# A graph and mixture-of-experts layer: third expert layer with stationary weights summed in PSUM, and four smaller changes

### Which function is being tuned?

```python
# x: (3125, 256) float32; 53125 edges (src, dst), sorted by dst; D = 256, 8 experts
xn = _layernorm(x)
x = x + gnn(xn, src, dst) + mix(xn)       # gnn: a * xn + (1 - a) * (segment_sum(norm * (xn @ W.T)[src], dst) + b)
                                          # mix: linear attention, then an MLP with gelu, + b2 + xn
z = _layernorm(x)
w = softmax(z @ Wr + br)                  # one weight for each node and expert
h = relu(bn1(einsum('fd,edh->feh', z, W1) + b1))
h = relu(bn2(einsum('feh,ehk->fek', h, W2) + b2))
y = einsum('feh,ehd->fed', h, Wo) + bo
x = x + einsum('fed,fe->fd', y, w)
```

### What does the change do?

Layer 3 now holds the weights still (128 x 128) and streams 448 nodes; the results of all eight experts are summed in two PSUM banks. For that the router weight is multiplied in before, onto the output of layer 2 (`weigh`, on VectorE). The weights come transposed: they go to DRAM (`wt_d`) and each expert's row is loaded back, spread over all 128 partitions. The output bias is a matmul of three stacked parts at the start of each sum (`bias`). The finished sum is copied to SBUF, transposed back on TensorE, and added to the held residual in the next group. The gathers are written out in full and take their indices from the window itself. The one-hots are stored in pairs, so that each matmul of the count reads them without gaps. `base_d` is gone: x is copied to `xc_d` within DRAM, and the constant row and (1 + a) times the normalised x are added when a tile needs them. The stores of `self_d` stand behind the loads of the windows in SyncE's queue, and the copy to `xc_d` behind those. The lines that are cut after the first line of a removed block stand in the kernel above.

```diff
--- before.py
+++ after.py
...
-            for i in range(4):
...
+            sp.wait_ge(S["bo_hi"], 1)
+            sp.wait_ge(S["bo_lo"], 1)
+            for r, part in enumerate((0, 0, 1)):
+                sp.dma_start(bos[EXP * r:EXP * r + EXP, :].bitcast(f32), bo_h[:, part, :].bitcast(f32)).then_inc(S["bo_in"], 16)
+            for i in range(4):
+                sp.wait_ge(S["xn_ready"], 7 * i + 7)
+                sp.dma_start(self_d.rearrange("(t p) d -> p t d", p=P)[:, 7 * i:7 * i + 7, :],
+                             xn[:, 7 * i:7 * i + 7, :]).then_inc(S["own_out"], 16)
+            sp.dma_start(xc_d.rearrange("(a b) d -> a (b d)", a=64), x_d.rearrange("(a b) d -> a (b d)", a=64))\
+                .then_inc(S["xc_out"], 16)
...
+            def send_weights(g, last):
+                after(sp, "l2_mul", g * EXP)
+                after(sp, "wr_used", g)
+                sp.wait_ge(S["mt_lo"], mt_count(g, W_AT - last) + 1)
+                settle(sp)
+                sp.dma_start(wt_d.rearrange("k r n -> r k n"), wT[:, :, :]).then_inc(S["wt_out"], 16)
+                sp.wait_ge(S["wt_out"], g * 16 + 16)
+            def load_weight(g, e):
+                settle(sp)
+                sp.dma_start(wb[:, e % 2, :],
+                             wt_d[0:1, TG * e:TG * e + TG, :].rearrange("k t n -> k (t n)").to_broadcast([128, GN]))\
+                    .then_inc(S[f"wb_in{e % 2}"], 16)
+            def load_rows(g):
+                rows = wt_d.rearrange("k (e t) n -> (k e) (t n)", t=TG)
+                sp.dma_start(wb[0:2 * EXP, 1, :], rows[EXP:3 * EXP, :]).then_inc(S["wr_in"], 16)
+                sp.dma_start(wb[2 * EXP:3 * EXP, 1, :], rows[EXP:2 * EXP, :]).then_inc(S["wr_in"], 16)
+            def next_base(q, t):
+                sp.wait_ge(S["bs_used"], q * TG + (t + 1))
+                load_base(q * TG + (t + 2), t % 2)
+            def group(g, prepare, ahead):
+                q, last = g + 1, int(not prepare)
+                send_weights(g, last)
+                load_weight(g, 0)
+                load_rows(g)
+                if ahead:
+                    sp.wait_ge(S["g_ps"], g * 2 + 4)
+                    load_xg(g + 2)
+                if not isinstance(g, int) or g:
+                    store(g - 1)
+                sp.wait_ge(S["wr_used"], g + 1)
+                load_weight(g, 1)
+                for e in range(EXP - 2):
+                    if prepare and e in (1, 2, 4) and (ahead or e < 4):
+                        next_base(q, e // 2)
+                    sp.wait_ge(S["l2_mul"], g * EXP + (e + 1))
+                    load_weight(g, e + 2)
+                if ahead:
+                    next_base(q, 3)
...
-            bv = base_d.rearrange("(t p) d -> p t d", p=P)
...
+            def gather_unit(t, u):
                 for s in range(US):
                     pool.indirect_dma_start(
                         G[:, u, s, :], None, table_d,
-                        bass.IndirectOffsetOnAxis(ap=idx[:, k, u * US + s:u * US + s + 1], axis=0),
+                        bass.IndirectOffsetOnAxis(ap=win[:, t, u * US + s, 0:1], axis=0),
                     ).then_inc(S[f"gath{u}"], 16)
-            def tile_index(t, k):
+            def tile_gathers(t):
                 pool.wait_ge(S["win_in"], (t + 1) * 16)
-                pool.tensor_copy(idx[:, k:k + 1, :], win[:, ds(t, 1), :, 0]).then_inc(S["idx_ready"], 1)
...
+                for u in range(2):
+                    after(pool, "unit_done", t * 2 - 1 + u)
...
-            pool.wait_ge(S["base_out"], 64)
+            pool.wait_ge(S["xc_out"], 16)
             pool.wait_ge(S["flag_sb"], 1)
...
-            with pool.Fori(TG // 2, NT // 2 - 1) as i:
...
+            for t in range(TG, NT):
+                tile_gathers(t)
...
                 if l:
-                    after(act, "y_ps", m * TG)
+                    after(act, "l2_mul", m + 1)
+                    after(act, "l3_done", m)
+                else:
+                    after(act, name + "_act", m * 2 + 2)
...
+            def y_out(g):
+                act.wait_ge(S["l3_done"], (g + 1) * EXP)
+                if not isinstance(g, int) or g:
+                    act.wait_ge(S["mp_ps"], out_count(g - 1) + TG)
+                act.activation(ysb[:, 0, :], YP[0][:, 0:GN], ACT.Copy).then_inc(S["y_evac"], 1)
...
-            act.wait_ge(S["xn_ready"], NT)
...
-                dve.tensor_tensor(oneA[:, k, :, :], iotaA[:, :, :],
...
+                for one, iota, m, i in ((oneA, iotaA, CA, 0), (oneB, iotaB, CB, 1)):
+                    dve.tensor_tensor(one[:, k, :, :, :],
+                                      iota[:, :, :].rearrange("p (o m) h -> p o m h", o=1)
+                                      .to_broadcast([EP, CH // 2, m, 2]),
+                                      ab_f[:, i, ds(c * CH, CH)].rearrange("p (j o h) -> p j o h", o=1, h=2)
+                                      .to_broadcast([EP, CH // 2, m, 2]), ALU.is_equal).then_inc(S["one_ready"], 1)
...
+                dve.tensor_tensor(bs[:, t % 2, 0, :], bs[:, t % 2, 0, :], brow[:, :], ALU.add)\
+                    .then_inc(S["row_added"], 1)
...
-                dve.tensor_tensor(x1[:, t, :], mp_of(q, t), bs[:, t % 2, 0, :], ALU.add).then_inc(S["mp_free"], 1)
+                if t == 0:
+                    after(dve, "held", q)
+                dve.scalar_tensor_tensor(out=x1[:, t, :], in0=bs[:, t % 2, 1, :], scalar=apl[:, 0:1], in1=mp_of(q, t),
+                                         op0=ALU.mult, op1=ALU.add).then_inc(S["mp_free"], 1)
                 dve.wait_ge(S["mp_free"], q * 8 + (t + 1))
+                dve.wait_ge(S["row_added"], q * TG + (t + 1))
+                dve.tensor_tensor(x1[:, t, :], x1[:, t, :], bs[:, t % 2, 0, :], ALU.add).then_inc(S["bs_used"], 1)
+                dve.wait_ge(S["bs_used"], q * TG + (t + 1))
...
-            def add_bias(g, t):
...
+                after(dve, "wt_out", g * 16)
+                w = MT[0:EXP * TG, 0:P]
+                dve.tensor_copy(wT[:, 0, :], w)
+                dve.tensor_copy(wT[:, 1, :].bitcast(f32r), w).then_inc(S["wt_hi"], 1)
+                dve.wait_ge(S["wt_hi"], g + 1)
+                dve.tensor_tensor(wT[:, 2, :].bitcast(f32r), w, wT[:, 1, :], ALU.subtract).then_inc(S["mt_lo"], 1)
+            def y_out(g):
+                dve.wait_ge(S["l3_done"], (g + 1) * EXP)
+                if not isinstance(g, int) or g:
+                    dve.wait_ge(S["mp_ps"], out_count(g - 1) + TG)
+                dve.tensor_copy(ysb[:, 1, :], YP[1][:, 0:GN]).then_inc(S["y_evac"], 1)
+            def out_add(g, t):
+                dve.wait_ge(S["mp_ps"], out_count(g) + (t + 1))
+                if t == 0:
+                    dve.wait_ge(S["held"], g + 1)
+                dve.tensor_tensor(xb[:, t, :], out_of(g, t), xb[:, t, :], ALU.add).then_inc(S["mp_free"], 1)
+            def hold(g):
+                after(dve, "out_sent", g * 16)
+                dve.tensor_copy(xb[:, :, :], x1[:, :, :]).then_inc(S["held"], 1)
+            def weigh(g, e):
+                m = g * EXP + e
+                after(dve, "l2_act", m * 2 + 2)
+                dve.wait_ge(S[f"wb_in{e % 2}"], (g * (EXP // 2) + (e // 2 + 1)) * 16)
+                dve.tensor_tensor(t2[:, :, :], t2[:, :, :], bc_out(wb[:, e % 2, :], 2), ALU.mult)\
+                    .then_inc(S["l2_mul"], 1)
...
+                weigh(g, EXP - 1)
                 cut_low("l2", g, EXP - 1)
-                add_expert(g, EXP - 2)
...
-                a2 = oneA[:, k, :, :].rearrange("p a (h j) -> p (a h) j", h=2)
-                b2 = oneB[:, k, :, :].rearrange("p b (h j) -> p h b j", h=2)
                 for j in range(CH // 2):
-                    ins = pe.matmul(CNT[:2 * CA, 0:2 * CB], a2[:, :, j], b2[:, :, :, j],
+                    ins = pe.matmul(CNT[:2 * CA, 0:2 * CB], oneA[:, k, j, :, :].rearrange("p a h -> p (a h)"),
+                                    oneB[:, k, j, :, :].rearrange("p b h -> p (b h)"),
...
-                for t in range(TG):
...
+                for c in range(2):
+                    w, out = slice(128 * c, 128 * c + 128), YP[c][:, 0:GN]
                     for k in range(2):
-                        pe.matmul(YP[t], h2[:, 0, k, w], whi[:, e, 2, k, :], start=k == 0, stop=False)
...
+                        pe.matmul(out, whi[:, e, 2, k, w], h2[:, 0, k, :], start=False, stop=False)
+                        pe.matmul(out, wlo[:, e, 2, k, w], h2[:, 0, k, :], start=False, stop=False)
+                        ins = pe.matmul(out, whi[:, e, 2, k, w], h2[:, 1, k, :], start=False,
+                                        stop=e == EXP - 1 and k == 1)
+                ins.then_inc(S["l3_done"], 1)
+            def bias(g):
+                pe.wait_ge(S["wr_in"], g * 32 + 32)
+                after(pe, "y_evac", g * 2)
+                for c in range(2):
+                    ins = pe.matmul(YP[c][:, 0:GN], bos[:, 128 * c:128 * c + 128],
```

(132 more changed lines are left out.)

142 lines of the change are left out of this document (44 added, 98 removed).

### Where does the old version spend its time?

The page is one execution under the profiler, slowest core; times in us unless marked ns, Lnnn a source line. Parts: engine busy times, 40 slices in busy tenths (PEclk is TensorE's granted clock), DMA queues, the critical chain, the costliest instruction groups (busy, mean ns, idle before and its releaser), DMA issues.

```text
span 879.1 us, 14586 instructions
## 1 busy us (share of the span) xinstructions
PE 800.8 (91%) x4518; PEld 722.4 (82%) x4518; DVE 504.5 (57%) x1094; ACT 448.1 (51%) x746; POOL 507.1 (58%) x523
## 2 busy tenths in 40 slices
PE   3892699977499999999999999999999999999996
PEld 2792477766388999899989998999899999988895
DVE  6867678763654556555645564555545554554444
ACT  2824445423565555554546455555555555453662
POOL 4122676666726777777767777677767777400000
PEclk9999999986669999999999999999999999999999
DMA  9886555566823343433344334333533333200000
GB/s 234 287 167 118 181 168 170 162 188 197 288 86 94 111 116 112 142 103 105 104 146 116 102 107 149 110 102 98 158 114 100 109 111 98 80 1 22 1 1 21
DMA packets 59863, 107.27 MB, mean 122 GB/s; under 512 B 13915, under 2 KB 43195, under 8 KB 59704
## 3 DMA queue, kind: packets, MB, share of 16 engines
q0 software_dynamic: 25824, 65.17, 27.2%
q1 hardware_dynamic: 28968, 29.78, 11.2%
q10 hardware_dynamic: 5040, 11.93, 3.7%
HBM read 84.34 MB, written 22.50 MB: 122 GB/s over the span
## 4 chain that ended last, share of the span: by engine, by line
PE 84%; DVE 5%; DMA 3%; issue 3%; ACT 3%; POOL 2%; DVEq 0%; SPq 0%; POOLq 0%; ACTq 0%; PEldq 0%
PE bank L1353 11%; PE bank L1458 6%; PE bank L1459 6%; PE bank L1460 6%; PE bank L1426 6%; PE bank L1440 5%; PE bank L1427 5%; PE bank L1428 5%; PE bank L1441 5%; PE bank L1446 5%; PE bank L1275 4%; PE bank L1541 2%; POOL G L432 2%; PE bank L1322 1%; PE bank L1517 1%
## 5 line engine op out<-in xcount | busy, mean ns | idle before, releaser
L432 POOL DMA_INDIRECT G<-table_d,idx x448 | 469.4, 1048 | 182.9 <-issue 144.2
L626 ACT ACTIVATE t<-bank,bnbi,bnsc 128x448 f32<-128x448 f32 x224 | 156.2, 723 | 161.4 <-PE bank L1446 81.9
L1081 DVE TENSOR_TENSOR h<-t,h 128x896 fp32r<-128x896 f32 x112 | 121.8, 1093 | 192.8 <-ACT h L636 192.8
L636 ACT ACTIVATE h<-t 128x896 fp32r<-128x896 f32 x112 | 105.6, 949 | 67.8 <-PE bank L1460 67.6
L1458 PE MATMUL bank<-whi,h 128*112 128x256 f32 x448 | 127.7, 285 | 3.8 <-DVE acc L1173 3.8
L1459 PE MATMUL bank<-wlo,h 128*112 128x256 f32 x448 | 126.5, 282 | 0.0
L1460 PE MATMUL bank<-whi,h 128*112 128x256 f32 x448 | 126.4, 282 | 0.0
L1353 PE MATMUL bank<-G,oh 128*112 128x512 f16 x448 | 116.2, 404 | 2.7 <-DMA G<-table_d,idx 2.7
L1353 PEld LDWEIGHTS bank<-G,oh 128*112 128x112 f16 x448 | 101.3, 283 | 7.7 <-DMA G<-table_d,idx 3.0
L1426 PE MATMUL bank<-x2T,whi 128*128 128x448 f32 x224 | 90.1, 402 | 0.9 <-DVE x2T L1113 0.9
L1173 DVE SCALAR_TENSOR_TENSOR acc<-bank,wn,acc 112x256 f32<-112x256 f32 x196 | 81.6, 476 | 4.6 <-PE bank L1460 4.6
(11 more groups left out here) (227 smaller groups left out, 1329.8 us busy)
## 6 DMA issues: line engine op xcount, KB each, us to landing
G<-table_d,idx POOLq DMA_INDIRECT x448
xnT_d<-xT ACTq DMA_DIRECT2D x28, 224.0 KB, 2.5
xg<-xnT_d SPq DMA_DIRECT2D x7, 896.0 KB, 5.3
wraw<-wffn_in ACTq DMA_DIRECT2D x7, 768.0 KB, 6.9
x_all<-x_in SPq DMA_DIRECT2D x4, 784.0 KB, 13.9
self_d<-xn SPq DMA_DIRECT2D x4, 784.0 KB, 6.9
base_d<-p_brow SPq DMA_DIRECT2D x4, 784.0 KB, 9.5
base_d<-x_all POOLq DMA_DIRECT2D x4, 784.0 KB, 16.5
```

Of the source, the lines that this page charges most:

```text
L432: pool.indirect_dma_start(G[:, u, s, :], None, table_d, bass.IndirectOffsetOnAxis(ap=idx[:, k, u * US + s:u * US + s + 1], axis=0),).then_ ...
L626: act.activation(buf[:, c, :], banks[c][:, 0:GN], ACT.Relu, bias=bnbi[:, l, e, c:c + 1], scale=bnsc[:, l, e, c:c + 1]).then_inc(S[name + " ...
```

### How long did it take before?

| what | before |
|---|---|
| time, median of 3 runs (lowest to highest) | 887.26 us (887.14 to 887.28) |
| the profiled execution's own time | 880.92 us |
| its span on the core | 879.1 us |
| granted TensorE clock, mean | 0.968 of full speed |
| TensorE matmul busy, 0 to 879.1 us | 800.8 us (91%), 4518 matmuls |
| VectorE, ScalarE, GpSimd busy | 504.5, 448.1, 507.1 us |
| from 184 to 265 us: matmul busy, clock | 58.03 of 81 us, 0.68 |
| from 265 to 860 us: matmul busy, clock | 591.43 of 595 us, 1.00 |

### Faster or slower?

The edit cost 1.1% of the run time.

The changed kernel took 891.36 us against 881.33 us for the kernel before, medians of 20 runs each taken beside each other; the ratio is 1.0112, with a 95% interval of 1.009 to 1.0133. It is slower by about 1.1%. (Single runs of the kernel before lie between 877 and 887 us, so a comparison goes by the ratio.) The profiled execution took 888.47 us, with a span of 886.7 us and a mean granted clock of 0.94.

The account below looks back on a forecast made before the run. The prediction took TensorE to bound the kernel from 265 to 860 us, and the count, gathers and flag before that. About 19 us saved in the groups less 8 gave 11 us, so 876 us, between 852 and 893.

Parts of the forecast that it names:

- 19 us won in the groups: Groups: layer 3 saves 19 us, old bias matmuls 17; new ones cost 3, output transposes 6, group openings and end 8.
- 8 us lost ahead of them: Before the groups: the count saves 14 us, but stores and copy give it back and cost 5 to 15 us more.
- let TensorE alone bound the groups: From 265 to 860 us: TensorE bounds the kernel, with 591.43 of 595 us being matmuls.
- VectorE's new multiplications lie off the path: In a group: VectorE loses 32 additions, gains eight multiplications, off the path if they finish under the next expert's matmuls.
- The sizes of the matmuls: Layer 3 of one expert in the groups: 2.83 us falls to 2.49, saving 19 us over 56 experts.
- The waits that the change adds: Where the weights' trip through DRAM opens a group, and at the end: 8 us lost.
- Ahead of the groups the mechanism: Count to flag: 14 us saved in the count, then GpSimd waits for stores and copy, reaching the flag near 195 to 200.
- the forecast's own terms: After the count: windows' loads of 97.5 us end near 165 us, then stores and copy of x take 35 to 45.
- The way to the other side: In the count: one-hot pairs at half speed on VectorE add some 20 us, giving about 900 us; strongest way, no chance given.

### Why was the prediction wrong?

The forecast was 11 us faster, by 19 us won in the groups less 8 us lost ahead of them. The kernel became 10 us slower, 891.36 against 881.33 us (ratio 1.0112): inside the stated range of 852 to 893 us, but on the other side of the kernel before. The main cause: GpSimd's gathers took over the pace of the groups, because VectorE's new multiplication made them longer, 1.145 instead of 1.054 us in the mean. With the multiplication cut to the first node of each row and everything else kept, the mean gather was 1.064 us and the kernel took 874.10 us, a ratio of 0.9921. With a quarter of the gathers left out from the fifth tile on the changed kernel took 875.87 us, a ratio of 0.9933 instead of 1.0112, while the same cut in the kernel before changed nothing (0.9991). Six groups of four tiles, from the first to the last transposition of the router weights, which comes once in a group, took 548.6 us in the profile before, 553.8 after, 544.0 with fewer gathers and 540.6 without the multiplication.

- **The forecast let TensorE alone bound the groups.** This step failed. Before the change 64 gathers of 1.054 us with 0.30 us between them take 86.7 us of a group of 91.4 us, 95%, and GpSimd's idle time waiting for TensorE was only 10.7 us of 460: the second engine stood a few per cent behind the first. At their old length the gathers would still have fitted, 86.7 us under the 87.5 to 88.7 that the forecast makes of a group (27 or 19 us less over seven groups); at 1.145 us they take 92.5. GpSimd's share of the span, 58% busy, hides how near it was, because the 0.30 us between two gathers do not count as busy and because it has nothing to do in the last 110 us.
- **The forecast said that VectorE's new multiplications lie off the path as long as they finish in time.** This is the step that turned the gain into a loss: they stayed off TensorE's path and lengthened GpSimd's gathers. VectorE's total work hardly changed (252.84 us busy from 300 to 760 us before, 249.32 after), but its kind did: additions that read one operand from PSUM went, and multiplications with both operands in SBUF came. A gather that starts under such an operation took 1.40 us, one that starts clear of it 0.98, and such starts rose from 85 to 126 of 323. Only 20 of the 126 start under a multiplication; 79 start under the old subtraction that makes the low half of a layer's output, and take 1.55 us, where before 63 took 1.37 and without the multiplication 73 took 1.35. So the multiplication costs most by moving the gathers under the subtraction behind it. That it does so in every case was not followed.

The Trainium skill states the rule, in "SBUF — State Buffer", Who interferes with whom: a VectorE instruction with two SBUF inputs contends with a GpSimd instruction that reads SBUF, and one with at most one SBUF input outside its two-port modes does not. The traces agree for the indirect gathers, which read their indices from SBUF: 1.40 against 0.98 us in the changed kernel, and 0.97 us for the 46 that start under the additions with one operand in PSUM in the kernel before. The same place adds that a tensor-tensor operation was not seen to stall a DMA that GpSimd issues; for these gathers the measured 1.40 us decides otherwise.

- **The sizes of the matmuls were right.** Layer 3 of one expert takes 2.49 us in the chain instead of 2.83, as forecast. With the gathers out of the way TensorE is busy 446.37 of 460 us at 90.7 us a group, so 88.0 us of a group against 91.4 before: 3.4 us saved, where the terms of the forecast make 27 / 7 = 3.9.
- **The waits that the change adds were put too low.** 8 us were estimated for the opening of the groups and the end. With fewer gathers TensorE waited 13.6 us of 460, 2.7 us a group or 16 us in six groups: of the 13.6 us 6.6 were for the additions of the output, which share one bank with the transposes, 3.7 for the copies of the transposed weights, and the rest for the residual and for issue. So of 3.4 us saved in a group 0.7 is left even without the gathers' hold, and the gathers take 1.6. In the last stretch, from the last transposition of the router weights to the end, TensorE waited 9.0 us instead of 4.4, and the stretch took 74.1 us instead of 72.1.
- **Ahead of the groups the mechanism was right.** The count's last matmul started at 54.5 us, 15 us before the old end of 69.7 (14 forecast), the windows' loads kept their length of 97.6 us, and GpSimd waited 19.34 us for the stores and the copy queued behind them; it read the flag at 193.44 us (195 to 200 forecast). In part that was luck: the forecast's own terms, loads that end near 165 us and 35 to 45 us for the stores and the copy, make 200 to 210, and the stores and the copy took only 25.8 us, from 167.69 to 193.44, since they ran side by side (10.6 us for a store and 20.5 for the copy, from issue to landing). With the stores put ahead of the count's results the flag was read at 166.56 us and the kernel took 875.34 us, a ratio of 0.9931. Only the price was off: the flag came 10 us later than before, and the first transposition of the router weights came at 258.8 us, as before at 258.4. Before, TensorE still had the last of these tiles and the products of the MLP's matrix to do after the flag (from 194.42 to 206.5 us), and its first MLP started at 209.4 us; in the changed kernel it was through with them at 192.8 us, during the wait, and the MLP started at 207.8 us. The load of the normalised x that the chain goes through between the flag and that start took 11.19 us, from 195.65. The 8 us of loss forecast there were 0. The way to the other side that the forecast named, pairs of one-hots at half speed on VectorE, did not occur: 950 ns for an operation against 980.
- **The clock does not explain it.** From 300 to 760 us the granted clock was 1.00 before and 0.99 after, and 0.99 as well with fewer gathers and without the multiplication, which both came out faster than the kernel before. It may be some 3 of the 5.2 us by which six groups were longer: the kernel before with fewer gathers, at 0.99, took 551.6 instead of 548.6 us for them.

The change thus lost twice about the same sum, each shown by a run of its own: 1.8 points (hundredths of the ratio) by the gathers (1.9 with the multiplication cut) and 1.8 points by the order of SyncE's queue. In the profile of the run with fewer gathers 9.8 us were won in the groups and 8 ahead of them, 3 of which are not explained; without the multiplication it was 13.2 us in the groups and 3 ahead. That the two gains would add up was not tried.

### What carries over to other kernels?

Before taking work from the engine that bounds a loop, add up every other engine's time for one turn of the loop with the gaps between its instructions, not its busy share: the gain ends where the second engine stands, here 5% below, and instructions there that grow by 9%, as the gathers did, turn it into a loss. When work moves between engines, look at where its operands lie as well as at how long it runs, since GpSimd's gathers took 1.40 us instead of 0.98 where they started under an operation of VectorE on two SBUF operands. And when an early stage is made faster, look at what stands in the queue behind it: here the stores that used to run beside the count came after the windows, with the new copy of x behind them, and the DMA queues moved 3 GB/s from 40 to 60 us.

### What did the runs show of the hardware?

An indirect gather of 128 rows takes 0.95 to 0.96 us on GpSimd when nothing disturbs it, with 0.30 us to the next, both written out and in a loop; the longest in the middle of the run took 1.8 to 2.0 us. Neither the loads of the weights nor writing the loop out changed that: with both, and without the multiplication, the mean was 1.064 us against 1.054 in the kernel before.
